# Row maxima of attention as 64-row products in two row tiles of TensorE

**Trace summary.** The page is one execution under the profiler, slowest core; times in us unless marked ns, Lnnn a source line. Parts: engine busy times, 40 slices in busy tenths (PEclk is TensorE's granted clock), DMA queues, the critical chain, the costliest instruction groups (busy, mean ns, idle before and its releaser), DMA issues. The chain is left out here.

```text
span 905.0 us, 27745 instructions
## 1 busy us (share of the span) xinstructions
PE 749.9 (83%) x11617; PEld 478.3 (53%) x11617; DVE 599.4 (66%) x1370; ACT 467.7 (52%) x966; POOL 268.6 (30%) x530
## 2 busy tenths in 40 slices
PE   6989999999999999986468589999994983139990
PEld 3546566656666666644257455666663561026770
DVE  3788888988899889853631327767767346753444
ACT  4758888888888888874224434334332212012222
POOL 2566543434343434341056240000000000015530
PEclk9999999999999999999669769999997995558995
DMA  6544453212221210002931253000000004001104
GB/s 190 170 108 107 122 124 104 80 57 58 56 58 56 58 57 18 5 3 61 287 97 40 65 202 115 1 1 1 1 1 1 0 1 142 0 10 40 40 24 148
DMA packets 41612, 61.31 MB, mean 68 GB/s; under 512 B 11364, under 2 KB 22317, under 8 KB 41488
## 3 DMA queue, kind: packets, MB, share of 16 engines
q1 hardware_dynamic: 37850, 52.05, 20.0%
q0 software_dynamic: 2304, 4.74, 2.0%
q10 hardware_dynamic: 1334, 2.75, 1.0%
HBM read 44.18 MB, written 15.07 MB: 65 GB/s over the span
## 5 line engine op out<-in xcount | busy, mean ns | idle before, releaser
L963 DVE CUSTOM_DVE_ANT_0 junk<-row,rest 128x1024 bf16<-128x1024 f32 x256 | 311.8, 1224 | 40.9 <-PE row L460 23.0
L723 ACT ACTIVATE prob<-score 128x512 f32<-128x512 f32 x512 | 276.4, 597 | 67.0 <-PE score L566 65.5
L566 PE MATMUL score<-stack 75*32 75x512 bf16 (+13 forms) x3968 | 168.1, 277 | 3.4 <-DMA stack<-neg_rows 2.2
L872 POOL TENSOR_TENSOR prob<-prob,prob_late 32x128 f32<-32x128 f32 (+1 forms) x260 | 118.4, 455 | 175.5 <-ACT prob L723 160.8
L595 PE MATMUL out_ps<-prob,v_aug 128*32 128x256 f32 x2048 | 156.6, 381 | 5.4 <-POOL prob L872 5.1
L460 PE MATMUL row<-stack 72*32 72x512 bf16 x1928 | 148.7, 379 | 0.3 <-issue 0.3
L566 PEld LDWEIGHTS score<-stack 75*32 75x32 bf16 (+1 forms) x3968 | 104.3, 96 | 69.3 <-ACT prob L723 7.4
L595 PEld LDWEIGHTS out_ps<-prob,v_aug 128*32 128x32 f32 x2048 | 62.8, 109 | 54.9 <-POOL prob L872 13.0
L1867 POOL MEMSET ones<- 128x128 bf16 x2 | 0.4, 204 | 234.9 <-POOLq L1308 215.9
L1581 PE MATMUL up_ps<-rows_t,up_w 128*128 128x320 f32 (+1 forms) x192 | 62.0, 449 | 5.8 <-DVE rows_t L1793 4.7
L2100 PE MATMUL outs<-vm_w,mixed 128*64 128x256 f32 x512 | 61.7, 381 | 1.8 <-issue 1.8
(11 more groups left out here) (308 smaller groups left out, 1053.5 us busy)
## 6 DMA issues: line engine op xcount, KB each, us to landing
stack<-parts_dram SPq DMA_DIRECT2D x32, 288.0 KB
stack<-parts_dram SPq DMA_DIRECT2D x96, 96.0 KB
parts_dram<-prob SPq DMA_DIRECT2D x12, 256.0 KB
parts_dram<-spare SPq DMA_DIRECT2D x12, 256.0 KB
results<-x_tok SPq DMA_DIRECT2D x12, 256.0 KB, 3.6
up_w<-in_L_ffn_w_dram SPq DMA_DIRECT2D x1, 2048.0 KB, 8.6
rows<-x_tok SPq DMA_DIRECT2D x8, 256.0 KB, 3.3
y<-results SPq DMA_DIRECT2D x8, 256.0 KB, 3.8
```

Of the source, the lines that this page charges most:

```text
L566: last = pe.matmul(out[c:c + SUB, a - begin:b - begin], tile[0:rows, half, 1, h, at + c:at + c + SUB], tile[0:rows, half, 0, h, a:b], star ...
L723: act.activation(prob[:, t, w * HALF:(w + 1) * HALF], score[n % NS][:, :], ACT.Exp).then_inc(score_read, 1)
L872: pool.tensor_tensor(own, own, late, ALU.add).then_inc(added, 1)
L963: dve.tensor_tensor_reduce(junk[:, slot % 2, :], row[slot % 2][:, :], rest[:, S - P - t * P:2 * S - P - t * P], 1.0, LOWEST, ALU.mult, ALU ...
```

**Old kernel.**

| what | value |
|---|---|
| median of 3 runs | 898.04 us (894.54 to 899.37) |
| span of the profiled execution | 905.0 us |
| PE busy, whole span | 749.9 us (83%) |
| DVE busy | 599.4 us (66%) |
| ACT busy | 467.7 us (52%) |
| row products (L460 MATMUL) | 1928 matmuls of 72*32 by 72x512, mean 379 ns |
| row maxima (L963 on DVE) | 256, mean 1224 ns, 40.9 us idle before them, 23.0 of it for the row products |
| exponentials (L723 on ACT) | 512, mean 597 ns, 67.0 us idle before them, 65.5 of it for the scores |
| 200 to 300 us of the span | PE 99.78, DVE 89.94, ACT 82.52 us busy of 100, granted clock 1.00, DMA share 0.20 |

**Task.**

```python
scores = jnp.einsum('bhqd,bhkd->bhqk', qh, kh) * scale
scores = jnp.clip(jnp.nan_to_num(scores, nan=-1000000000.0), -CLAMP, CLAMP)
decay = jnp.exp(-LAMBDA_DECAY * TIME_STEP * jnp.abs(idx[:, None] - idx[None, :]))
scores = scores * decay[None, None, :, :]
scores = jnp.clip(jnp.nan_to_num(scores, nan=-1000000000.0), -CLAMP, CLAMP)
attn = jax.nn.softmax(scores, axis=-1)
out = jnp.einsum('bhqk,bhkd->bhqd', attn, vh)
```

**Patch.** For all pairs of heads but the first, the row products use 64 of the 72 rows: the product of the two smallest parts is left out. The first 512 keys are multiplied from partitions 0 to 63, the last 512 from a second copy of the 64 rows in partitions 64 to 127, loaded into buffers that are free by then. The order is: column tile 0 from the lower, then from the upper rows, column tile 1 likewise, and so on. The first pair keeps 72 rows, and its load and all others of that half come in more transfers. Two reductions on VectorE for the overflow test (`reach`) move ahead of the first row maxima, since their input's memory becomes a buffer, and the clock-keeping matmuls read another tile.

```diff
+def load_below_last(sp, to, rows, side, loaded):
+
+    of, last = NPART * HD, NPART - 1
+    width = rows.shape[-1]
+    if side == 0:
+        sp.dma_start(to[0:last * of], rows[0:last * HD].unsqueeze(1).to_broadcast([last * HD, NPART, 2, width])).then_inc(loaded, 16)
+        sp.dma_start(to[last * of:KROW], rows[last * HD:of].unsqueeze(1).to_broadcast([HD, last, 2, width])).then_inc(loaded, 16)
+    else:
+        for a in range(last):
+            sp.dma_start(to[a * of:(a + 1) * of], rows).then_inc(loaded, 16)
+        ends = rows.rearrange("(d k) h t -> d k h t", k=NPART)[:, 0:last]
+        heads = [slice(0, 2)] if width == S else [slice(n, n + 1) for n in range(2)]
+        for n in heads:
+            sp.dma_start(to[last * of:KROW, n], ends[:, :, n]).then_inc(loaded, 16)
...
+    if half == 0:
+        to = stack[0:KR, 0, side, h:h + 2, :]
+        load_below_last(sp, to, rows, side, loaded)
+        ninth = rows[last * HD:of] if side == 0 else rows.rearrange("(d k) h t -> d k h t", k=NPART)[:, last]
+        sp.dma_start(to[KROW:KR], ninth).then_inc(loaded, 16)
...
+def load_upper_rows(sp, dram, queries, keys, pair, loaded):
+
+    h, group = 2 * (pair % 2), pair // 2
+    load_below_last(sp, queries, dram["parts"][0, 0, :, group, h:h + 2, :], 0, loaded)
+    load_below_last(sp, keys, dram["parts"][1, 0, :, group, h:h + 2, S // 2:S], 1, loaded)
+
+
+KROW = KR - HD
+LOADS = (3 + NPART + 1, 1 + NPART)
+UPPER_LOADS = 2 + NPART + 1
...
+        upper = [mem["y"][:, :, :].rearrange("p t d -> p (t d)").bitcast(BF16), x_t[:, :].bitcast(BF16)]
+        upper_q = [u[P - KROW:P, 0:2 * S].rearrange("p (h s) -> p h s", h=2) for u in upper]
+        upper_k = [u[P - KROW:P, 2 * S:3 * S].rearrange("p (h s) -> p h s", h=2) for u in upper]
...
+            def fill_upper(pair):
+
+                if pair == 1:
+                    sp.wait_ge(valued, 4)
+                elif pair == 2:
+                    sp.wait_ge(squared, 2)
+                    sp.wait_ge(reached, 2)
+                else:
+                    sp.wait_ge(row_ready, slot_at["row", (pair - 1) * 2 * SB - 1] + 1)
+                load_upper_rows(sp, dram, upper_q[pair % 2], upper_k[pair % 2], pair, upper_in[pair % 2])
+
+            fill_upper(1)
...
-                pe.matmul(out, ident[:, :], x_t[:, 0:WARM], start=True, stop=True)
+                pe.matmul(out, ident[:, :], x_tok[:, 0:WARM // D, :], start=True, stop=True)
...
+                pair = m // 2
                 out = free_row(slot_at["row", n])
-                for half in range(2):
-                    last = by_columns(out[:, half * HALF:(half + 1) * HALF], tile[0:KR, 0, 0, h, t * P:(t + 1) * P],
-                                      tile[0:KR, 0, 1, h, half * HALF:(half + 1) * HALF])
+                at = slice(t * P, (t + 1) * P)
+                if pair == 0:
+                    for half in range(2):
+                        last = by_columns(out[:, half * HALF:(half + 1) * HALF], tile[0:KR, 0, 0, h, at],
+                                          tile[0:KR, 0, 1, h, half * HALF:(half + 1) * HALF])
+                else:
+                    halves = ((tile[0:KROW, 0, 0, h, at], tile[0:KROW, 0, 1, h, 0:HALF]),
+                              (upper_q[pair % 2][:, m % 2, at], upper_k[pair % 2][:, m % 2, :]))
+                    for c in range(0, P, 32):
+                        for half, (queries, keys) in enumerate(halves):
+                            last = pe.matmul(out[c:c + 32, half * HALF:(half + 1) * HALF], queries[:, c:c + 32], keys,
+                                             start=True, stop=True)
                 last.then_inc(row_ready, 1)
...
+                reach(0, side)
+            dve.wait_ge(reached, 2)
```

More of the change, by code:

```diff
@@ L106 @@
 LOWEST = -3.0e38
+def load_below_last(sp, to, rows, side, loaded):
[11 more added lines that the diff above has]
+            sp.dma_start(to[last * of:KROW, n], ends[:, :, n]).then_inc(loaded, 16)
 def load_side(sp, dram, stack, pair, half, side, loaded):
-    h, group, of = 2 * (pair % 2), pair // 2, NPART * HD
+    h, group, of, last = 2 * (pair % 2), pair // 2, NPART * HD, NPART - 1
     rows = dram["parts"][side, half, :, group, h:h + 2, :]
-    if side == 0:
+    if half == 0:
[3 more added lines that the diff above has]
+        sp.dma_start(to[KROW:KR], ninth).then_inc(loaded, 16)
+    elif side == 0:
         sp.dma_start(stack[0:KR, half, 0, h:h + 2, :], rows.unsqueeze(1).to_broadcast([of, NPART, 2, S])).then_inc(loaded, 16)
@@ L117, in load_side @@
             sp.dma_start(stack[a * of:(a + 1) * of, half, 1, h:h + 2, :], rows).then_inc(loaded, 16)
-LOADS = 1 + NPART
+def load_upper_rows(sp, dram, queries, keys, pair, loaded):
[5 more added lines that the diff above has]
+UPPER_LOADS = 2 + NPART + 1
 LEAD = 15
@@ L206, in attention @@
         v_staged = sem("v_staged")
+        upper_in = [sem(f"upper_in{i}") for i in range(2)]
         row_ready, row_done = sem("row_ready"), sem("row_done")
@@ L361, in _ @@
             store_neg(sp, 1)
+            fill_upper(2)
             sp.wait_ge(rows_set, 2)
@@ L371, in _ @@
             store_neg(sp, 3)
+            fill_upper(3)
             for n in range(1, 4):
@@ L380, in _ @@
             store_neg(sp, 5)
+            fill_upper(4)
             store_two(0)
@@ L401, in _ @@
                                 store_two(m - 5)
+                        if n == 2 and pair - 1 < PAIRS:
+                            fill_upper(pair - 1)
                     if n != 2 and pair < PAIRS:
@@ L407, in _ @@
                 for pair in range(2):
-                    sp.wait_ge(stacks_in[half][pair], LOADS * 16)
+                    sp.wait_ge(stacks_in[half][pair], LOADS[half] * 16)
         @block.tensor
@@ L472, in rows_loaded @@
                     pair = n // (2 * SB)
-                    pe.wait_ge(stacks_in[0][pair % 4], (pair // 4 + 1) * LOADS * 16)
+                    pe.wait_ge(stacks_in[0][pair % 4], (pair // 4 + 1) * LOADS[0] * 16)
+                    if pair:
+                        pe.wait_ge(upper_in[pair % 2], (pair + 1) // 2 * UPPER_LOADS * 16)
             def wide_row_unit(n):
@@ L549, in score_unit @@
                 if t == 0 and part == 0:
-                    pe.wait_ge(stacks_in[1][m // 2 % 4], (m // 8 + 1) * LOADS * 16)
+                    pe.wait_ge(stacks_in[1][m // 2 % 4], (m // 8 + 1) * LOADS[1] * 16)
                     if m < 2 * GH and m % 2 == 0:
@@ L964, in row_unit, with reach @@
                                          1.0, LOWEST, ALU.mult, ALU.max, top[:, m % 2, t:t + 1]).then_inc(row_done, 1)
+            def reach(b, side):
+                n = 2 * b + side
+                values = raw[0][:, side, :] if b == 0 else parts[1][0][:, side, 0, :]
+                if b:
+                    dve.wait_ge(part[1][0], 1 + side)
+                    dve.wait_ge(reached, n - 1)
+                dve.tensor_tensor_reduce(junk[:, n % 2, :], values, values, 1.0, 0.0, ALU.mult, ALU.max,
+                                         extent[:, n:n + 1]).then_inc(reached, 1)
+            for side in range(2):
+                reach(0, side)
+            dve.wait_ge(reached, 2)
             dve.wait_ge(rest_in, 16)
@@ L985, in finish @@
                 last.then_inc(row_done, 1)
[L987 to L997, removed]
             def judge():
@@ L1029, in _ @@
                         dve.wait_ge(neg_chain, NEG_STEPS * NH)
-                        for b in range(B):
-                            for side in range(2):
-                                reach(b, side)
+                        for side in range(2):
+                            reach(1, side)
                         judge()
```

**Effect.** The edit cost 1.3% of the run time.

| | before | after |
|---|---|---|
| median | 896.31 us (894.54 to 899.37, 4 runs) | 909.82 us (903.68 to 914.13, 4 runs) |
| ratio to before, 95% interval | | 1.0127 [1.0073, 1.0182] |
| span of the profiled execution | 905.0 us | 908.6 us |
| DMA traffic | 61.31 MB | 67.23 MB |

The kernel became slower, by 13.5 us or 1.3%.

A forecast was written before the change was run, and what follows sets the result against it. TensorE was taken to bound the kernel: 0.22 us saved less 0.14 us for shape changes leaves 0.08 us, over 240 tiles 19 us, against perhaps 1 us for the longer first load. Forecast 880 us, range 848 to 914.

The forecast's parts named there:

- the price of a change of shape: TensorE entering and leaving the 64-row shape each step: estimated 0.07 us per change, 0.14 us a step.
- the second row tile: Row products on TensorE: all eight matmuls stream together, saving 0.22 us for each of 240 tiles, 53 us at most.
- gaps of 0.10 and 0.16 us: Extra time around the 128-column transposes behind the weighing, taken as partly for loading wider weights.
- TensorE sets the pace: Where the change acts, TensorE takes 1.32 us a step; VectorE, at 1.14 us, and ScalarE have slack.
- the early reductions and the longer first load: Ahead of the first maximum: first pair's load adds perhaps 1 us; two VectorE reductions fall into idle time.
- the opposite way: Each shape change drains the array for 0.17 us, a step loses 0.12 us: 927 us; slower by over 0.5%, chance 0.30.
- the additional loads: Later in the kernel, the additional loads fall into an almost idle DMA; no size given.

**Why the prediction was wrong.**

The forecast was a gain of 18 us; the kernel lost 13.5 us (896.31 to 909.82 us).

**Main cause.** Going from 75-row or 128-row matmuls to 64-row ones, and back, holds TensorE for about 0.1 us each time, and there are two such changes in each of 240 steps. A small 64-row product put by itself into the kernel before lengthened a step by 0.20 us more than the same product with 72 rows, whose shape is that of its neighbours. With both halves of the keys multiplied from the lower 64 rows, so with the two changes and no overlap of row tiles, a step took 0.23 us more than with 72 rows; with both row tiles it took 0.20 us less than that. So the overlap paid back about what the changes cost: a head went from 10.93 to 11.17 us, 6.2 us over 29 heads. The change had no gain to set against its other costs, and lost here about half of the 13.5 us. With the matmuls alone put back to 72 rows and all the new loads kept, the head was at 10.93 us again. The median was then 902.77 us, where the kernel before took 895.60 us on that chip; by the ratios that is 0.48% less than with the change, with overlapping intervals, so it is the heads that show the cause and not the medians. The Trainium skill, "TensorEngine Tiling (Array Packing)", Key Properties, says that changing the tiling mode, not merely the tile, drains TensorE. The trace agrees, with the 0.10 us above: behind a change the weight loads are not issued ahead of their matmuls, and the profile has 19.5 us of idle "issue" ahead of them in 100 us of the span (11.2 and 8.3 us), where before it names next to none.

**The step that failed** is the price of a change of shape. The prediction had the second row tile save 0.22 us a step and put a change at 0.07 us, two a step. It got there from gaps of 0.10 and 0.16 us seen beside 128-column transposes, on the thought that part of these was the loading of wider weights. That discount was too large: between 32-column shapes a change is 0.10 to 0.12 us, so 0.20 to 0.23 us of the 0.26 us stay. The margin was 0.22 less 0.14 us, so 0.04 us more per change used it up. The gaps taken without a discount would have given a loss of 0.04 us a step, about 10 us.

**What held.** TensorE sets the pace in that stretch (99.78 of 100 us busy from 200 to 300 us); the two row tiles overlap (using the lower rows alone for both halves cost 1.59 us more a head, 0.20 us a step, against the 0.22 us forecast). For the early reductions and the longer first load some 1 us was put ahead of the first row maximum: it began at 36.54 instead of 36.01 us, and at 34.55 us with the row products back at 72 rows and all else of the change kept, so no cost stands out there. The prediction also named the opposite way: with the array drained for 0.17 us at each change it had 927 us. The mechanism was that one, at six tenths of that size.

**What was not foreseen.** In the profiled execution after the change TensorE waited 2.69 us for the first negated maxima and then ran at a granted clock of 0.50 (1.2 GHz) for about 12 us, so the first head took 14.15 instead of 10.38 us. Filling that wait with matmuls kept the clock at 1.00 and the first head at 10.45 us, with a median of 904.74 us; by the ratios to before this is 3.4 us, with overlapping intervals. But the fall is not the change's alone: the kernel before with a small 72-row product had it too, behind a wait of 1.1 us, while the kernel before waited 2.25 us and stayed at 1.00. So the length of this wait does not by itself tell whether the clock falls. On the other side, two fewer reductions in the last head gave back 3.1 us.

**What stays open.** With the matmuls back at 72 rows and the wait filled, the kernel still took 1.0056 [1.0016, 1.0097] of the time before. In its profiled execution two heads behind a gap of TensorE of 2.08 us near 133 us took 6.5 us more than before, in part at half the clock; a gap near that place was 0.26 us before the change and 0.83 us after. The profile names no cause for it. The prediction had the additional loads fall into an almost idle DMA; here it was not, as its share before the change was 0.24 to 0.69 in the stretches of 10 us from 110 to 150 us. The additional 5.9 MB of loads, the fill's own 1.5 us and this gap are candidates; none was tried by itself. The totals also differ where no row products and none of their loads are left: from the last late scores to the end the profiled executions took 499.1 us before, 494.2 us after and 487.7 to 492.3 us in the other six, and no run shows why.

**What to carry to other kernels.**

Before products are packed into more row tiles, count how often the stream of matmuls changes between shapes: here a change cost 0.10 to 0.12 us and the second row tile saved 0.20 us per block of eight 512-column matmuls, so a block that enters and leaves its shape once a step gained nothing. By these numbers, packing of this kind needs either longer runs in one shape or neighbours of the same shape; neither was tried here. A gap seen beside one odd instruction (here 0.10 and 0.16 us) was a better price for a change of shape than the discounted one; a small product put between two blocks measures it directly.

**What the runs showed that had not been expected.**

With two changes of shape a step and no overlap to shorten it, and likewise with the small 64-row product, the granted clock fell near 56 us and then stood at 0.50 until about 165 us, although TensorE's records show it busy without a gap (30.00 of 30.00 us in 100 to 130 us). Heads took 22.98 us there and 12.76 us after the clock rose. In the profiled execution with both row tiles the fall ended after about 12 us. The long fall is why these two runs took 992.87 and 995.43 us and not some 950 us (an estimate: their first five heads took some 45 us more than five later ones): their totals say little about the price of a change, their steady heads do.
